# A two-layer graph network on one core: 44 steps on rows of x, indices as the first load, additions of the last stage on the Pool

### What does this kernel compute?

```
h = relu(layernorm(x))                               # x: 3125 x 256; 50000 edges sorted by dst
hp = relu(h @ W_pool.T + b_pool)
neigh = segment_max(hp[src] * weight, dst)           # 0 where a node has no edge
x = x + h @ W_self.T + b_self + neigh @ W_neigh.T + b_neigh
h = relu(layernorm(x))
# layer 2: for each edge a message and an attention weight from h[src], h[dst] and the edge's type
agg = segment_sum(messages * edge_weight, dst) / max(segment_sum(edge_weight, dst), 1)
y = h + gelu([h, gain * agg + beta] @ up_W1 + up_b1) @ up_W2 + up_b2
x = x + layernorm(y) * ln_g + ln_b
```

### What does the change do?

One row block in every 8 (it was 9) after the first is made from x, 11 blocks in place of 10, and the offsets of their work in the chain move with it. The load of the chain's source indices is issued before the first block of x, and only the padding is cleared ahead of it. The last full history blocks are stored in pairs of steps. Two of the third group's node rows are gathered ahead of the first root, and the first half of messages(0) is issued ahead of turn_n(2). In the last stage the final addition to x moves from VectorE to the Pool for all groups but the last, the last group's root from the Pool to ScalarE, the turns become transposes, and 7 warm-up matmuls stand where there were 14.

```diff
-    XQ0, XQS, NX = 12, 9, 10
+    XQ0, XQS, NX = 12, 8, 11
...
-                load_x(eng, 0)
...
+                eng.dma_start(chain_src[0:96, :], rows_of[0:96, :]).then_inc(src_in, 16)
                 eng.wait_ge(src_set, 1)
-                eng.dma_start(chain_src[0:WIN, :], rows_of[0:WIN, :]).then_inc(src_in, 16)
+                eng.dma_start(chain_src[96:WIN, :], rows_of[96:WIN, :]).then_inc(src_in, 16)
...
-                for i in range(2, NG, 2):
+                for i in range(0, NG, 2):
                     load_x(eng, i)
...
+                for n in range(NG + 1, NX - 2):
+                    store_edges(n)
...
-                eng.memset(chain_src[:, :], 0).then_inc(src_set, 1)
+                eng.memset(chain_src[96:P, CL:CH], 0).then_inc(src_set, 1)
...
-                                                 ((12, -4), (14, -2), (22, 14), (24, 16), (32, 32)))
+                                                 ((12, 2), (14, 4), (22, 14), (24, 16), (32, 30)))
...
             def stores(q):
+                if q < NHJ - 3:
+                    return [(q * HJ, (q + 1) * HJ)]
                 if q < NHJ - 1:
-                    return [(q * HJ, (q + 1) * HJ)]
+                    return [(j, j + 2) for j in range(q * HJ, (q + 1) * HJ, 2)]
...
-                root(0)
                 eng.wait_ge(mend_out, 16)
-                node_rows(eng, 2, ngb[0])
+                node_rows(eng, 2, ngb[0], range(0, 2))
+                root(0)
+                node_rows(eng, 2, ngb[0], range(2, GN))
...
                 turn_h(0)
+                messages(0, range(0, 2))
                 turn_n(2)
+                messages(0, range(2, GN))
...
# last stage, Pool
+                    if i < NG - 1:
+                        eng.wait_ge(var_ready, i + 1)
+                        eng.tensor_tensor(rs[:, g], ve[:, g], power[:, 0:GN], ALU.pow).then_inc(rs_ready, 1)
+                    if i >= 1:
+                        o = slice((i - 1) * GN * D, i * GN * D)
+                        eng.wait_ge(gained, i)
+                        eng.tensor_tensor(x[:, o], y[(i - 1) % 3][:, :], x[:, o], ALU.add).then_inc(out_ready, 1)
...
# TensorE
-                        ins = eng.matmul(bank(i % 2)[:, k * WIN:(k + 1) * WIN], acc[0:WIN, at:at + P],
-                                         ident[0:WIN, 0:WIN], start=True, stop=True)
+                        ins = eng.transpose(bank(i % 2)[:, k * WIN:(k + 1) * WIN], acc[0:WIN, at:at + P], ident[0:WIN, 0:WIN])
...
-                keep_warm(14)
+                keep_warm(7)
...
# ScalarE
+                    if i == NG - 1:
+                        eng.activation(sroot[:, GN:GN + 1], power[:, 0:1], ACT.Sqrt, scale=-1.0)
+                    if i == NG:
+                        eng.wait_ge(var_ready, NG)
+                        eng.activation(sroot[:, 0:GN], ve[:, (NG - 1) * GN:NG * GN], ACT.Sqrt).then_inc(rs_ready, 1)
...
# VectorE
+                    if i == NG - 1:
+                        eng.reciprocal(rs[:, g], sroot[:, 0:GN]).then_inc(bn, 1)
...
-                        eng.wait_ge(gained, i + n + 1)
-                        xp = x[:, (i * GN + k0) * D:(i * GN + k1) * D]
-                        eng.tensor_tensor(xp, yp, xp, ALU.add).then_inc(out_ready, 1)
+                        if i == NG - 1:
+                            eng.wait_ge(gained, NG + 2 * n)
+                            xp = x[:, (i * GN + k0) * D:(i * GN + k1) * D]
+                            eng.tensor_tensor(xp, yp, xp, ALU.add).then_inc(gained, 1)
```

More of the change, by code:

```diff
@@ L340, in edge_rows @@
                                                bass.IndirectOffsetOnAxis(ap=chain_src[:, j:j + 1], axis=0)).then_inc(sem, 16)
-                eng.wait_ge(src_in, 16 * 3)
+                eng.wait_ge(src_in, 16 * 4)
                 for n in range(2, NX):
@@ L492, in gnn_two_layers, with node_rows @@
         mend = up[:, 3584:3584 + D]
-        def node_rows(eng, i, to):
-            for k in range(GN):
+        def node_rows(eng, i, to, ks=range(GN)):
+            for k in ks:
                 t = i * GN + k
@@ L555, in gnn_two_layers @@
             nsl = s("nsl", [NGR, NT], fp32)
-            nsl_i = s("nsl_i", [NGR, NT], i32)
-            zero = s("zero", [NGR, NT], fp32)
+            nsl_i = end_z[0:NGR, :].bitcast(i32)
             cum = s("cum", [NGR, NT], fp32)
@@ L1045, in chain @@
                         q = j // HJ
-                        eng.wait_ge(saved[q % RINGH], 16 * (q // RINGH))
+                        eng.wait_ge(saved[q % RINGH], 16 * sum(len(stores(p)) for p in range(q % RINGH, q, RINGH)))
                     if j > 0:
@@ L1059, in set_pads @@
                     eng.memset(cnt[:, :], 0.0)
-                    eng.memset(zero[:, :], 0.0)
                     eng.memset(zeros_n[:, :], 0.0)
@@ L1106, in slots @@
                         after(eng.tensor_copy(nsl[:, :], nsl_i[:, :]))
-                        after(eng.tensor_tensor_scan(cum[:, :], nsl[:, :], zero[:, :], 0.0, ALU.add, ALU.add))
+                        after(eng.tensor_tensor_scan(cum[:, :], nsl[:, :], zeros_n[0:NGR, :], 0.0, ALU.add, ALU.add))
                     if part == 2:
@@ L1499, in _ @@
                                            bass.IndirectOffsetOnAxis(ap=want[0:NGR, k:k + 1], axis=0)).then_inc(nat_in, 16)
+                eng.wait_ge(mend_out, 16)
+                node_rows(eng, 2, ngb[0], range(0, 2))
                 root(0)
-                eng.wait_ge(mend_out, 16)
-                node_rows(eng, 2, ngb[0])
+                node_rows(eng, 2, ngb[0], range(2, GN))
                 for i in range(1, NG):
@@ L1572, in turn_h, with messages @@
                     ins.then_inc(t_ready, 1)
-                def messages(i):
+                def messages(i, ks=range(GN)):
                     eng.wait_ge(hT_ready, i + 1)
-                    for k, m in enumerate(tiles_of(i)):
+                    for k, m in [(k, m) for k, m in enumerate(tiles_of(i)) if k in ks]:
                         if i >= 1 and k == 2:
@@ L1623, in _ @@
                 turn_h(0)
+                messages(0, range(0, 2))
                 turn_n(2)
+                messages(0, range(2, GN))
                 for i in range(NG):
-                    messages(i)
+                    if i > 0:
+                        messages(i)
                     if i + 2 < NG:
@@ L1963, in gnn_two_layers @@
             u = s2("u", [P, 2 * GW4], fp32)
+            sroot = s("sroot", [WIN, GN + 1], fp32)
             hb = qw[0:WIN, 0:2 * NT * D].bitcast(fp32)
@@ L2009, in _ @@
                     put_windows(i * GN, (i + 1) * GN)
-                eng.wait_ge(out_ready, NG)
+                eng.wait_ge(gained, NG + 1)
                 put_windows((NG - 1) * GN, NT - 2)
-                eng.wait_ge(out_ready, NG + 1)
+                eng.wait_ge(gained, NG + 3)
                 full = (NT - 1) * WIN
@@ L2023, in _ @@
                     g = slice(i * GN, (i + 1) * GN)
-                    eng.wait_ge(var_ready, i + 1)
-                    eng.tensor_tensor(rs[:, g], ve[:, g], power[:, 0:GN], ALU.pow).then_inc(rs_ready, 1)
+                    if i < NG - 1:
[5 more added lines that the diff above has]
+                        eng.tensor_tensor(x[:, o], y[(i - 1) % 3][:, :], x[:, o], ALU.add).then_inc(out_ready, 1)
             @block.tensor
@@ L2159, in shifts @@
                     eng.wait_ge(rs_ready, i + 1)
+                    if i == NG - 1:
+                        eng.reciprocal(rs[:, g], sroot[:, 0:GN]).then_inc(bn, 1)
+                        eng.wait_ge(bn, 2 * NG + 1)
                     eng.scalar_tensor_tensor(out=nb[:, g], in0=mv3[:, g, 0], scalar=-1.0, in1=rs[:, g],
```

### What did one profiled run look like?

One profiled execution on the slowest core, in us unless ns is written; L12 is line 12 of the kernel. 1 busy time (PEld: TensorE's weight loads), 2 busy tenths in 40 slices (PEclk: granted clock), 3 DMA queues, 4 the chain that ended last, 5 costly groups with the idle time before them and its releaser, 6 DMA issues. The chain is left out here.

```text
span 1238.7 us, 19342 instructions
## 1 busy us (share of the span) xinstructions
PE 1047.0 (85%) x5241; PEld 789.6 (64%) x5241; DVE 915.3 (74%) x2702; ACT 643.4 (52%) x1547; POOL 829.6 (67%) x868
## 2 busy tenths in 40 slices
PE   6538889889649750789989999999999999999994
PEld 5424455546428420678767777777777777777783
DVE  6668686558766754457678888888888888888768
ACT  5434545435654544233356666666666666666564
POOL 5777777777777777552477777777777777777112
PEclk9865555555555555899999999999999999999998
DMA  9968776967766776446567777777777777777242
GB/s 267 294 162 280 262 253 222 355 238 243 266 212 226 253 241 211 149 149 164 157 200 220 232 239 233 233 232 231 231 234 232 236 232 232 232 233 232 83 101 82
DMA packets 103082, 272.00 MB, mean 220 GB/s; under 512 B 21351, under 2 KB 42375, under 8 KB 96836
## 3 DMA queue, kind: packets, MB, share of 16 engines
q0 software_dynamic: 53856, 164.87, 44.1%
q1 hardware_dynamic: 47332, 104.15, 25.2%
q10 hardware_dynamic: 1792, 1.75, 0.6%
HBM read 197.12 MB, written 72.44 MB: 218 GB/s over the span
## 5 line engine op out<-in xcount | busy, mean ns | idle before, releaser
L1524 POOL DMA_INDIRECT gbuf<-pm_d,srcs x350 | 335.5, 959 | 121.4 <-issue 102.5
L777 POOL DMA_INDIRECT gath<-hp_d,chain_src x351 | 332.2, 947 | 107.1 <-issue 98.3
L1050 DVE SCALAR_TENSOR_TENSOR hist<-hist,smask,ps 128x256 f32<-128x256 f32 x390 | 186.9, 479 | 143.0 <-ACT ps L821 128.5
L821 ACT ACTIVATE ps<-gath,chain_w 128x256 f32<-128x256 f32 x351 | 150.7, 466 | 202.6 <-DMA gath<-hp_d,chain_src 133.9
L1751 ACT ACTIVATE ps<-ps 128x512 f32<-128x512 f32 x210 | 122.1, 582 | 192.1 <-PE ps L1659 192.1
L1659 PE MATMUL ps<-gbuf,ident 128*128 128x256 f32 x700 | 210.0, 382 | 0.0
L1657 PE MATMUL ps<-qw,halves 128*128 x1254 | 206.2, 274 | 4.1 <-DVE qw L1857 4.1
L1920 DVE TENSOR_TENSOR acc<-ps,acc 112x272 f32 x418 | 182.3, 436 | 14.0 <-PE ps L1681 10.3
L1681 PE MATMUL ps<-gbuf,placed 128*112 128x272 f32 x700 | 174.7, 393 | 1.2 <-ACT placed L1770 1.2
L1657 PEld LDWEIGHTS ps<-qw,halves 128*128 128x128 bf16 x1254 | 123.1, 98 | 73.8 <-issue 5.3
L1941 DVE CUSTOM_DVE_ANT_0 gbuf<-ps,w2b 128x256 f32<-128x256 f32 x350 | 133.8, 420 | 46.7 <-ACT ps L1751 46.7
(11 more groups left out here) (303 smaller groups left out, 1633.3 us busy)
## 6 DMA issues: line engine op xcount, KB each, us to landing
hist_d<-hist SPq DMA_DIRECT2D x48, 1024.0 KB, 4.8
wn<-node_row_d SPq DMA_DIRECT2D x26, 224.0 KB, 3.5
key<-node_row_d SPq DMA_DIRECT2D x26, 224.0 KB, 3.5
gath<-hp_d,chain_src POOLq DMA_INDIRECT x351, 3.6
gbuf<-pm_d,srcs POOLq DMA_INDIRECT x350, 3.8
xg_d<-xs SPq DMA_DIRECT2D x8, 512.0 KB
xr<-xg_d SPq DMA_DIRECT2D x8, 512.0 KB, 6.3
hb_d<-gbuf SPq DMA_DIRECT2D x7, 448.0 KB, 3.3
```

The lines of the kernel that those rows point to most:

```text
L777: eng.indirect_dma_start(row_at(j), None, hp_d[:, :], bass.IndirectOffsetOnAxis(ap=chain_src[:, j:j + 1], axis=0)).then_inc(got[slot_of(q) ...
L821: eng.activation(weighted_at(j), row_at(j), ACT.Copy, scale=chain_w[:, j:j + 1]).then_inc(gw_ready, 1)
L1050: eng.scalar_tensor_tensor(out=state_at(j), in0=state_at(j - 1) if j else first_state[:, :], scalar=smask[:, j:j + 1], in1=weighted_at(j), ...
L1524: eng.indirect_dma_start(gath3(g % RING)[:, k, 0:2 * D], None, pm_d[:, :], bass.IndirectOffsetOnAxis(ap=srcs[:, g * SG + k:g * SG + k + 1] ...
```

### How fast was the old version?

| | before |
|---|---|
| median of 3 runs | 1243.22 us |
| profiled execution's own time | 1240.79 us |
| span of its records | 1238.7 us |
| busy PE, VectorE, ScalarE, Pool | 1047.0, 915.3, 643.4, 829.6 us |
| granted TensorE clock, mean | 0.815 |
| the gathers of hp_d (L777, 351) | 332.2 us busy, 947 ns each |
| the steps (L1050, 390) | 186.9 us busy, 479 ns each |
| last root (L2025, 7) | 12.5 us busy, 1788 ns each |

### What happened to the run time?

Run time went up by 0.56%.

The kernel after takes 1250.27 us (median of 4 runs, 1248.42 to 1252.59) beside 1243.14 us before (median of 4 runs): the ratio is 1.0056, 95% interval [1.0036, 1.0075]. The interval lies above 1, so the kernel is slower, by 7.1 us; 1233.7 us had been forecast, with a range that ended at 1238.5.

The account below looks back on a forecast made before the run. Up to 500 us the Pool's back-to-back gathers were taken to bound the kernel. The terms 3.2 + 0.5 + 1.4 + 2.2 + 1.2 + 1.0 = 9.5 us took 1243.2 to 1233.7 us, range 1230.5 to 1238.5.

Parts of the forecast that it names:

- The addition leaves VectorE: Last stage: the 1.23 us addition off VectorE gains 0.4 us in each of three groups, 1.2 us, and 1.0 us in the last.
- rival: Last stage: Pool additions and VectorE hold each other up by 2 us in six groups, 12 us: 1246 us; slower 0.06.
- up to the last stage 3.7 us had been forecast: Before the last stage: 3.2 us from indices landing sooner and 0.5 us from the third stage's earlier gathers and messages.
- that the root would limit the gain: Last stage: the Pool's root took 1.92 us and ended hardly before the addition, so only 0.4 us per group was counted.
- the 1.0 us that was forecast: Last group of the last stage: 1.0 us gained, where ScalarE takes the root.
- Seven warm-up matmuls fewer and the turns as transposes: Last stage: fewer warm-ups give 1.4 us; transposes save some 0.45 us per turn, about five times on the path, 2.2 us.
- the 1.4 us of the forecast: Start of last stage: seven warm-ups fewer, half of 3.36 us, cut to 1.4 by the scaling that must finish.
- The indices of the gathers 3.2 us sooner: Start: indices loaded ahead of x's first block land 3.2 us sooner (an estimate), and the whole gather chain moves with them.
- Four gathers moved from rows of hp to rows of x: First stage: four gathers change kind, 391 in all either way, so nothing is expected from that count.
- The stores of the last history blocks in pairs of steps: First stage: the history in pairs is not on the Pool's gather chain, so no gain is counted.
- The third stage, with two gathers of node rows and half of the messages issued sooner: TensorE's 3.3 us idle for group 2's node rows shrinks; about 0.5 us gained, since the root itself comes later.

### Why was the prediction wrong?

The cause of the slower kernel is the move of the final additions of the last stage from VectorE to the Pool. With that one part put back on VectorE the changed kernel took 1239.6 us instead of 1250.3; with that part alone added to the kernel before it took 1254.3 us instead of 1243.4. The Pool takes the root of a group's variances, and in five groups the end of that root releases both the Pool's addition, 2.3 us, and VectorE's small multiply for the shifts (the mean times the reciprocal root, four numbers for each partition); in the last group, where ScalarE takes the root, the two meet as well. The addition starts some 0.06 us ahead. Both read two operands from SBUF, and the multiply then takes 2.30 us instead of 0.16 us in every group but the first. With a wait that lets the multiply go first, and the addition still on the Pool, the kernel took 1239.4 us.

The last stage, in the traces of the six kernels (from its first sums on VectorE to the first sum of rows, and from there to the end of the last addition):

| kernel | to the first sum of rows | from there to the end |
|---|---|---|
| before | 14.65 us | 48.27 us |
| with the change | 12.31 us | 58.27 us |
| the change, additions on VectorE | 12.31 us | 47.95 us |
| before, with additions on the Pool | 14.64 us | 59.54 us |
| the change, addition behind the shifts | 12.30 us | 47.55 us |
| the change, x loaded first | 12.31 us | 58.26 us |

A sign of the hold stood in the kernel before. Its first root of the last stage, with VectorE idle, took 1.05 us; the six behind it, each beside VectorE's multiply by lng, took 1.91 to 1.92 us:

```profile
1191.01 1.05 POOL L2025 TENSOR_TENSOR rs_c<-ve_c,power 112x4 f32<-112x4 f32 x1 [39.47 <-DVE ve_c L2155]
```

Point by point:

- *The addition leaves VectorE: a gain of 1.2 us in middle groups and 1.0 us in the last.* This is the step that failed. In its sum the prediction used the root on the Pool, 1.92 us beside VectorE's work, only as a bound on the gain. It was a sign of the hold itself, as the root of 1.05 us shows. The stretch that was to shrink by 2.2 us grew by 10.0 us. The prediction did name this way as its rival (a hold of 2 us in each of six groups, 12 us in all, 1246 us) and gave a slower kernel a chance of 0.06. That was too small: the two operations do not meet by accident, since one root releases both in five of the six groups. The rival's price was near (2.15 us in each group, 10.0 us in all); the kernel was slower still than 1246 us because other gains fell short too: up to the last stage 3.7 us had been forecast, and the two traces start it at the same time.
- *What the addition is worth once the shifts go first.* With the addition behind the shifts the stretch is only 0.7 us shorter than before (47.55 against 48.27 us). A middle group takes 6.46 us instead of 6.71, because the root then sets the time at which the shifts can start; that the root would limit the gain was right. In the last group ScalarE's root lets the shifts start 1.42 us after the variances instead of 2.47, the 1.0 us that was forecast. But the Pool's addition then holds the next multiply, by lng, which takes 1.88 us instead of 0.69, so that kernel still pays 1.2 us of the same hold. With all additions on VectorE ScalarE's root brings nothing: the shifts start 2.68 us after the variances, behind the addition.
- *Seven warm-up matmuls fewer and the turns as transposes: 1.4 + 2.2 us.* The part up to the first sum of rows is 2.34 us shorter in all four kernels that have them. The first turn starts 1.46 us sooner, the 1.4 us of the forecast. Three turns stand in this part, and each fell by some 0.5 us (8 records in 1.06 us before, 4 in 0.55 us after). Not all of it arrived: behind the first two, TensorE's weight load waits 0.34 us for ScalarE. One more turn gains 0.5 us: from the first group's variances to the second's it is 5.61 us instead of 6.12 with all additions on VectorE. The later turns lie where VectorE is the slower engine. So of 3.6 us some 2.85 came.
- *The indices of the gathers 3.2 us sooner, as the first load.* Wrong in the trace after: they landed at 9.05 us instead of 8.91. In the two other traces with this start they landed at 6.75 and 6.42 us, against 8.21 to 8.91 us with x first, so it is worth up to 2.5 us. But the first block of x came some 4.5 to 6 us later, and the Pool then stood 2.1 to 4.6 us at the end of the stage (with the old start 0.3, 0.6 and, once, 4.0 us). With x loaded first again, and all else changed, the kernel took 1247.6 us; so the new order gained nothing in the end. It probably lost something, but whether that is 2.7 us is not settled.
- *Four gathers moved from rows of hp to rows of x, no gain.* Right: the gathers stay 1.25 us apart in both kinds.
- *The stores of the last history blocks in pairs of steps, nothing.* Probably wrong by some 1.7 us. From the start of the last gather to the first gather of node rows it is 9.44 and 9.51 us in the two traces without the change and 7.55 to 7.89 us in the four with it; the last row itself lands 2.8 to 3.1 us after its gather starts instead of 4.7. No run put the stores back alone, so it is not shown that they did this.
- *The third stage, with two gathers of node rows and half of the messages issued sooner: 0.5 us.* TensorE's wait of 3.3 us is gone, as forecast. From the first gather of node rows to the last root it was 84.4 and 85.1 us without the change and 82.4, 82.6, 82.8 and 85.7 us with it. Part of this can be TensorE's granted clock: from 530 to 535 us it was 0.53, near the lower of its two levels (1.2 GHz), in the trace of 85.7 us, 0.66 in the kernel before, and 1.00 in the other three with the change. So a gain is likely, but its size is not settled.

The Trainium skill, "SBUF — State Buffer", section "SBUF: two separate sides", says that VectorE and GpSimd (the Pool) share a pair of SBUF ports as an exclusive lock: of a VectorE operation with two SBUF inputs and a GpSimd operation that reads SBUF, the one that starts first has it for its whole instruction. These traces agree: 0.16 us became 2.30 us beside an addition of 2.33 us, to its end. The same page of the Trainium skill, section "Who interferes with whom", says that a VectorE instruction with at most one SBUF input and outside the two-port modes does not contend; the sums with one operand from PSUM that ran beside the Pool's addition, 1.16 us for two of u and 1.22 us for one of y, agree: they are no longer than in the kernel before.

### What carries over to other kernels?

Before work is moved from VectorE to the Pool, list what VectorE does in the same microseconds. Count each of its operations with two operands in SBUF as waiting for the end of a Pool instruction that reads SBUF and started first, however short it is itself: here 0.16 us became 2.30 us and 0.69 us became 1.88 us. A short operation loses most when one event releases both; a wait that puts the short one first took the loss away here. And a Pool instruction that takes 1.92 us beside VectorE's multiply where it takes 1.05 us beside an idle VectorE is already a sign of this.

### What did the runs show of the hardware?

- The Pool needs 2.33 to 2.37 us for an addition of 112 x 1024 elements that VectorE does in 1.23 us.
- The granted clock of TensorE fell for some 3.4 us at the end of the third stage of some executions and not of others, with the same instructions: behind an idle stretch of 1.84 us it was 0.60 in the kernel before, most of the window at the lower of its two levels (1.2 GHz), and 1.00, the upper level (2.4 GHz), in the kernel after, and the same four matmuls took 1.91 instead of 1.03 us. The two windows (start:end, length, busy time and instructions of PE, PEld, DVE, ACT and POOL, granted clock, DMA share, GB/s), first before, then after:

```profile
600.00:604.00 4.00, 4.00 (x12) 3.21 (x12) 1.21 (x2) 0.60 (x1) 2.65 (x1) 0.60 0.40 115
```

```profile
600.00:604.00 4.00, 3.22 (x15) 2.86 (x16) 2.99 (x4) 0.60 (x1) 0.86 (x1) 1.00 0.59 189
```

It went with 20.7 us from the last root of the third stage to the first gather of the fourth, instead of 19.0 us, and was seen in three of the six traces, with the change as well as without. So 1.7 us of what separates two single traces can be this, and not the kernels.
